# One main tile per group of 128 edges, edge tables built inside the projection, rows normalized on GpSimd and ScalarE, and filler transposes in the edge phase of a graph layer

## The chip, the cores and the metric

One NeuronCore of a Trainium2 chip runs the whole program in one launch. The metric is the device time of that launch in microseconds (us). The engines are named as the profile names them: PE is TensorE (PEld its weight loads), DVE is VectorE, ACT is ScalarE, POOL is GpSimd, SP is SyncE.

## The reference, cut to what matters

6250 nodes with 256 features, 200000 edges sorted by destination. A graph attention layer, a linear attention layer and a mixture of experts follow each other:

```
xn = layernorm(x)
xl = xn @ W;  a_src, a_dst = per-head products of xl (8 heads of 32)
logits = leaky_relu(a_src[src] + a_dst[dst])       # edges, and one self loop per node
alpha = softmax of logits over the edges of one dst
gnn = layernorm(sum over edges of alpha * xl[src] into dst) * gamma + beta
mix = linear attention(xn): rmsnorm, q k v, context, w_out, rmsnorm
x = x + gnn + mix;  x = x + experts(layernorm(x))  # two chosen experts for all nodes
```

`dst` is sorted, `src` is not: the sum needs one gathered row of `xl` (264 floats: 256 features and 8 logits) for each edge.

## The kernel before, in words

Nodes are cut into T = 49 tiles of 128 (the last has 106), edges into GR = 1563 groups of 128. The destinations of a group mostly lie in one node tile; at 48 boundaries between tiles a group reaches into two. The kernel works on *pairs* of a group and a tile, PAIRS = 1563 + 48 = 1611, padded to QUADS * 4 = 1616, four pairs to a quad (QUADS = 404), four quads to a turn of the loop (101 turns).

`pair_tables` (L102) builds the tables first: DMAs copy `src` and `dst` into `edges_dram` by groups, small DMAs fetch the first and last `dst` of each group, VectorE counts how many groups lie below each tile (L250 to L278) and makes for each pair its tile (`tile_f`) and its group (`row_i`), GpSimd gathers the groups by pair (L219), TensorE turns them (L323) and ScalarE writes `src_idx` and `dst_loc`. VectorE makes the weights `w_xl`, `w_qk` on the way. The Block ends, and `project` (L328) begins: for each of 49 tiles TensorE transposes the normalized rows (L484), ScalarE copies the high part (L510), VectorE makes the low part (L436), TensorE makes six products (L498), ScalarE copies the result to `acc` and `node_logit` (L525, L526). Tiles are taken by sevens; VectorE also makes the statistics (L412) and the seven normalized rows (L430) of the next seven, and signals `s_xn` once for all of them. SP stores each seven into `xl_dram` and waits for all stores at the end of the Block.

`edge_phase` (L529) runs the 404 quads. For quad q with u = q mod 4: ScalarE copies four indices (L760), GpSimd issues four gathers of 128 rows into `rows` (L673), ScalarE makes one-hot matrices from `dst_loc` (L778, L782), TensorE transposes them (L1138), ScalarE copies them out (L765), TensorE fetches the node logits by them (L1145), VectorE makes the edge logits (L958 to L967), ScalarE the exponentials (L769, L770), VectorE scales the gathered rows, two pairs at a time (L973), TensorE sums each pair into a bank (L1155), and VectorE adds that to the accumulator of the pair's tile (L979), whose number it loads from `pair_tile`. The rows buffer holds four quads; GpSimd gathers quad q + 4 when the four sums of quad q are done. At the ends of quads other work is put in by turn, in the order of `segments`: self loops (3 turns), rows of the attention projection (25), key parts, key maximum (3), keys (7), queries (7), context, mix (25), norms, rest (25), and four turns with nothing. `combine` and `experts` follow in Blocks of their own.

```
pool.wait_ge(s_sum, q * 4 + 4)
pool.wait_ge(s_idx, q + (U + 1))
pool.sem_inc(s_fence, 1)
gather(u)
```

Of the kernel before, what the change touches and what calls it, by code (L numbers as in the profile page):

```python
# [12 lines left out]
ALU = mybir.AluOpType  # L13
# [19 lines left out]
GE = P  # L33
GR = -(-E // GE)
PAIRS = GR + T - 1
NOWHERE = T * P
U = 4
QUADS = -(-PAIRS // (4 * U)) * U
PC = -(-(QUADS * 4 + 16) // P)
MH, MD = 4, 32  # L40
# [14 lines left out]
def gps_layer(nc, x, src, dst, W, att_src, att_dst, gnn_bias, gnn_gamma, gnn_beta, w_qkv, mem_kv, w_out, b_out,  # L55
              g_out, g_pre, Wr, br, W1, b1, W2, b2, ffn_gamma, ffn_beta, xl_dram, edges_dram,
              pair_dram, out):
# [6 lines left out]
    with top:  # L64
# [8 lines left out]
        with ExitStack() as attention:  # L73
# [5 lines left out]
            ones_bf = sa("ones_bf", [P, P], BF16)  # L79
# [5 lines left out]
            with ExitStack() as projection:  # L85
                sp, _ = alloc(projection)
                w_xl = sp("w_xl", [P, 2, 2, QKV0], F32R)
                xin = sp("xin", [P, 2, SUP, D])
                mv = sp("mv", [P, T, 2])
                pair_tables(nc, dst, src, edges_dram, pair_dram, ident, iota_row, ones, ones_bf, src_idx, dst_loc,  # L90
                            pair_tile, x, W, att_src, att_dst, w_qkv, g_pre, w_xl, w_qk, xin, mv, acc,
                            bank)
                project(nc, x, w_xl, xin, mv, row_scale, row_shift, row_again, rnorm, xl_dram, acc, node_logit, qkv,
                        ident, bank)
            edge_phase(nc, x, w_qk, row_scale, row_shift, row_again, rnorm, mem_kv, w_out, b_out, g_out, gnn_beta, xl_dram, acc,
# [6 lines left out]
def pair_tables(nc, dst, src, edges_dram, pair_dram, ident, iota_row, ones, ones_bf, src_idx, dst_loc, pair_tile,  # L102
                x, W, att_src, att_dst, w_qkv, g_pre, w_xl, w_qk, xin, mv, acc, bank):

    full = E // GE
    rest = E - full * GE
    with ExitStack() as ctx:  # L110
        def sb(name, shape, dt=F32):
            return ctx.enter_context(nc.sbuf_tensor("pt_" + name, shape, dt))

        def sem(name):
            return ctx.enter_context(nc.semaphore(name))

        pad = sb("pad", [1, 4 * GE], I32)
# [3 lines left out]
        first_i = sb("first_i", [P, 2 * PC], I32)  # L121
        first_f = sb("first_f", [P, 2 * PC])
        start_i = sb("start_i", [P, T + 1], I32)
        start_f = sb("start_f", [P, T + 1])
        below = sb("below", [P, 2 * PC, T + 1], BF16)
        group_count = sb("group_count", [P, 2, T + 1])
        count = sb("count", [P, T])
        one_t = sb("one_t", [P, T])
        base = sb("base", [P, T + 1])
        shift = sb("shift", [P, T])  # L130
        step = sb("step", [P, T])
        pair_i = sb("pair_i", [P, PC], I32)
        pair_f = sb("pair_f", [P, PC])
        reached = sb("reached", [P, PC, T])
        product = sb("product", [P, PC, T])
        tile_f = sb("tile_f", [P, PC])
        tile_i = sb("tile_i", [P, PC], I32)
        tile_node = sb("tile_node", [P, PC])
        row_f = sb("row_f", [P, PC])
        row_i = sb("row_i", [P, PC], I32)  # L140
        group = sb("group", [P, PC, 2 * GE], I32)

        whole, taken, buffers = flat(acc[:]), 0, []
        for n, width in ((PC, 2 * GE), (2, QKV0 + 3 * MHID), (2, D), (4, D)):
            buffers.append(whole[:, taken:taken + n * width].rearrange("p (n w) -> p n w", n=n))
            taken += n * width
        group_f, w, att, att_w = buffers
        gp = sb("gp", [P, 2])
        bn = sb("bn", [P, SUP, 6])
        s_w, s_x = sem("s_w"), sem("s_x")  # L150
        s_group = [sem(f"s_group{c}") for c in range(PC)]
        s_iota, s_pad, s_edges, s_first = sem("s_iota"), sem("s_pad"), sem("s_edges"), sem("s_first")
        s_below, s_counts, s_row, s_table = (sem("s_below"), sem("s_counts"), sem("s_row"),
                                                      sem("s_table"))
        s_pt, s_gf, s_tr, s_idx, s_chain = sem("s_pt"), sem("s_gf"), sem("s_tr"), sem("s_idx"), sem("s_chain")
        block = ctx.enter_context(nc.Block())
        COPIES = 8

        @block.sync
        def _(sp):  # L160

            sp.dma_start(edges_dram[0:full, 0:GE], src[0:full * GE].rearrange("(r w) -> r w", w=GE)).then_inc(s_edges, 16)
            sp.dma_start(edges_dram[0:full, GE:2 * GE], dst[0:full * GE].rearrange("(r w) -> r w", w=GE)).then_inc(s_edges, 16)
            sp.dma_start(edges_dram[full:full + 1, 0:rest], src[full * GE:E].rearrange("(r w) -> r w", r=1)).then_inc(s_edges, 16)
            sp.dma_start(edges_dram[full:full + 1, GE:GE + rest], dst[full * GE:E].rearrange("(r w) -> r w", r=1)).then_inc(s_edges, 16)
            sp.wait_ge(s_pad, 2)
            sp.dma_start(edges_dram[full:full + 1, rest:GE], pad[0:1, 0:GE - rest]).then_inc(s_edges, 16)
# [1603 lines left out]
```

## Time and profile before

| | us |
|---|---|
| median of 3 runs (lowest, highest) | 2625.84 (2615.47, 2635.03) |
| the profiled execution, and its span | 2627.35, 2625.5 |
| PE busy, share of the span | 2180.7, 83% |
| DVE busy | 1817.4, 69% |
| ACT busy | 1501.7, 57% |
| POOL busy | 1682.0, 64% |
| 1616 gathers of L673 on POOL | 1538.5 busy, 617.1 idle before them |

A line of the profile names an engine, a line of the kernel and what is written and read; busy time counts only execution, so the time that an engine takes to issue its next instruction is idle time in it, with the releaser "issue". The span is cut by the stages: tables to about 42 us, projection to 124, edge phase to 2207, then `combine` and `experts`.

### The profile page before, as it was taken

How to read it: one execution, taken by the hardware profiler on the slowest of the kernel's cores; microseconds unless marked ns; L12 is line 12 of the kernel's file. 1: busy time of each engine (PE TensorE's matmuls, PEld its weight loads, DVE VectorE, ACT ScalarE, POOL GpSimd, SP SyncE). 2: the span in 40 equal slices, each digit the busy share in tenths (PEclk: the TensorE clock that was granted, in tenths of full speed). 3: DMA queues.
4: the chain of work that ended last, by engine and by line, in shares of the span. 5: the costliest groups of instructions: out<-in, count | busy, mean ns of one | idle time of the engine just before them, and what ended most of it. 6: DMA issues, size and time to landing. Idle time of an engine off the chain costs nothing. (4 is left out here: it accounts for less than half of the span.)

```text
span 2625.5 us, 52523 instructions
## 1 busy us (share of the span) xinstructions
PE 2180.7 (83%) x11332; PEld 1723.9 (66%) x11333; DVE 1817.4 (69%) x5311; ACT 1501.7 (57%) x4532; POOL 1682.0 (64%) x1826
## 2 busy tenths in 40 slices
PE   3678888888888888888888888888888885579998
PEld 3666666666666666666766676656666663579997
DVE  6677666666677777766666666777777767955655
ACT  2546666666545655566666665565655653345553
POOL 2067777777767777777777777777777775722220
PEclk9979999999978988889889887898888887579999
DMA  4434444444333333333334333444444432010001
GB/s 124 157 100 119 121 120 125 120 121 121 109 90 97 105 106 106 107 106 108 107 105 109 107 107 110 118 120 123 121 120 118 118 108 51 0 41 15 29 15 42
DMA packets 124210, 258.96 MB, mean 99 GB/s; under 512 B 34426, under 2 KB 71493, under 8 KB 124134
## 3 DMA queue, kind: packets, MB, share of 16 engines
q0 software_dynamic: 78192, 220.24, 31.3%
q1 hardware_dynamic: 39830, 35.02, 4.3%
q10 hardware_dynamic: 6112, 2.77, 0.4%
q8 instruction: 38, 0.62, 0.1%
q14 instruction: 38, 0.31, 0.0%
HBM read 244.91 MB, written 14.61 MB: 99 GB/s over the span
## 5 line engine op out<-in xcount | busy, mean ns | idle before, releaser
L673 POOL DMA_INDIRECT ed_rows<-xl_dram,ed_idx x1616 | 1538.5, 952 | 617.1 <-issue 456.9
L1155 PE MATMUL bank<-ed_rows,ed_hot 128*128 128x264 f32 x3232 | 1088.5, 462 | 285.7 <-DVE acc L979 284.7
L1155 PEld LDWEIGHTS bank<-ed_rows,ed_hot 128*128 128x128 f32 x3232 | 603.3, 215 | 505.2 <-DVE acc L979 375.0
L979 DVE TENSOR_TENSOR acc<-acc,bank 128x264 f32 x1616 | 690.0, 427 | 159.7 <-PE bank L1155 117.5
L973 DVE TENSOR_TENSOR ed_rows<-ed_rows,bank 128x512 f32<-128x512 f32 x808 | 551.7, 683 | 356.7 <-issue 274.3
L765 ACT COPY ed_hotT<-bank 128x512 f32<-128x512 f32 x404 | 236.4, 585 | 708.7 <-PE bank L1138 708.7
L1145 PEld LDWEIGHTS bank<-node_logit,ed_hotT 128*128 128x128 f32 x3232 | 449.8, 212 | 138.9 <-issue 127.8
L778 ACT ACTIVATE ed_apart<-iota_row,dst_loc 128x128 f32<-128x128 f32 x1616 | 516.6, 395 | 0.3
L1145 PE MATMUL bank<-node_logit,ed_hotT 128*128 x3232 | 466.6, 278 | 5.4
L1138 PE MATMUL bank<-ident,ed_hot 128*128 128x128 f32 x1616 | 286.7, 307 | 7.9 <-ACT ed_hot L782 7.4
L1138 PEld LDWEIGHTS bank<-ident,ed_hot 128*128 128x128 f32 x1616 | 234.1, 161 | 81.3 <-ACT ed_hot L782 22.3
L782 ACT ACTIVATE ed_hot<-ed_apart 128x512 f32<-128x512 f32 x404 | 254.5, 630 | 12.8
L1478 POOL TENSOR_TENSOR ex_y<-ex_y,ex_b2r 128x256 f32<-128x256 f32 x49 | 34.6, 738 | 217.9 <-PE bank L1703 168.2
L1716 PE MATMUL bank<-ex_yT,ex_w 128*128 128x512 f32 (+1 forms) x672 | 152.8, 373 | 5.3 <-DVE ex_w L1594 5.3
L1727 PE MATMUL bank<-ex_w,ex_hT 128*128 128x256 f32 x1176 | 147.2, 281 | 1.1 <-DVE ex_hT L1536 1.1
L1727 PEld LDWEIGHTS bank<-ex_w,ex_hT 128*128 128x128 f32 x1176 | 145.2, 188 | 3.4 <-DVE ex_hT L1536 1.6
L958 DVE TENSOR_TENSOR ed_logit<-ed_rows,bank 128x32 f32<-128x32 f32 x404 | 73.9, 183 | 102.7 <-DMA ed_rows<-xl_dram,ed_idx 98.9
L1657 ACT ACTIVATE ex_hT<-bank,ex_b1c 128x512 fp32r<-128x512 f32 (+1 forms) x112 | 71.2, 636 | 118.9 <-PE bank L1716 118.5
L1716 PEld LDWEIGHTS bank<-ex_yT,ex_w 128*128 128x128 f32 x672 | 118.9, 190 | 18.3 <-issue 5.6
L1536 DVE TENSOR_TENSOR ex_hT<-bank,ex_hT 128x512 fp32r<-128x512 f32 (+1 forms) x112 | 69.6, 622 | 87.4 <-ACT bank L1658 85.9
L769 ACT ACTIVATE bank<-ed_logit 128x32 f32<-128x32 f32 x404 | 76.8, 190 | 91.5 <-DVE ed_logit L967 90.9
L1349 PE MATMUL bank<-cb_mv,acc 128*128 128x1 f32 (+1 forms) x196 | 42.9, 353 | 54.7 <-DVE cb_shift L1268 54.7
(261 smaller groups left out, 1789.7 us busy)
## 6 DMA issues: line engine op xcount, KB each, us to landing
ed_rows<-xl_dram,ed_idx POOLq DMA_INDIRECT x1616
ed_base<-in_x SPq DMA_DIRECT2D x48, 256.0 KB
xl_dram<-acc SPq DMA_DIRECT2D x6, 924.0 KB
out<-ex_res SPq DMA_DIRECT2D x6, 896.0 KB
xin<-in_x SPq DMA_DIRECT2D x4, 896.0 KB, 7.1
xin<-in_x ACTq DMA_DIRECT2D x2, 896.0 KB, 10.6
ex_w_in<-in_L_ffn_W SPq DMA_DIRECT2D x2, 512.0 KB, 4.1
ex_res<-in_L_ffn_W SPq DMA_DIRECT2D x2, 512.0 KB, 5.4
```

The costliest lines, as they stand in the source:

```text
L673: nc.gpsimd.indirect_dma_start(out=rows[:, m, :], out_offset=None, in_=xl_dram, in_offset=bass.IndirectOffsetOnAxis(ap=idx[:, m:m + 1], ax ...
L765: nc.scalar.copy(hotT[:, u % 2, :], bank[2 + u % 2][:]).then_inc(s_hotT, 1)
L769: nc.scalar.activation(edge_weight(u), logit[:, u % 2, :, :], ACT.Exp).then_inc(s_exp, 1)
L778: done = nc.scalar.activation(apart[:, k, :], iota_row[:], ACT.Square, bias=dst_loc[:, ds(q * 4 + k, 1)])
L782: nc.scalar.activation(hot[:, u, :, :], apart[:], ACT.Relu, bias=1.0, scale=-1.0).then_inc(s_hot, 1)
L973: V.tensor_tensor(f, f, w.unsqueeze(3).to_broadcast([P, 2, H, C]), ALU.mult).then_inc(s_scaled, 1)
L979: V.tensor_tensor(into, into, bank[m % 2][:, 0:ROW], ALU.add).then_inc(s_added, 1)
L1138: last = nc.tensor.transpose(bank[2 + u % 2][:, k * P:(k + 1) * P], hot[:, u, k, :], ident[:])
L1145: last = nc.tensor.matmul(bank[4 + u % 2][:, 2 * H * k:2 * H * (k + 1)], hotT[:, u % 2, k * P:(k + 1) * P], node_logit[:, ds(tiles[k], 1), ...
L1155: nc.tensor.matmul(bank[m % 2][:, 0:ROW], hot[:, u, m, :], rows[:, 4 * u + m, :], start=True, stop=True).then_inc(s_sum, 1)
L1716: done = nc.tensor.matmul(unit_bank(h, n), w1[:, wp, n // FC, k, (n % FC) * P:(n % FC + 1) * P], row_T(yp, h, k), start=(k == 0 and m == 0 ...
L1727: done = nc.tensor.matmul(tile_bank(t), hT[:, hp, ef, g * P:(g + 1) * P], w2[:, wp, ef // FC, ef % FC, :], start=(ef == 0 and m == 0), sto ...
```

## The change

- **Tables.** A group now belongs to one *main* tile, that of its 64th edge, so the main pairs are the groups in their order (QUADS = 391 + 12 = 403). The 48 boundary pieces stand apart in the last quads (u = 3) of the twelve turns 48 to 59, "mixed" turns, which the `mix` work fills. A boundary is covered by one gather of 128 rows around it (two half groups of 64 edges), used for two pairs, one for each tile: such a quad issues two gathers for four pairs. In it VectorE scales one row buffer at a time, both sums read the same buffer, and the node logits of the two pairs are added in TensorE.
- **Front.** `pair_tables` and `project` become one Block, `front`. `src` and `dst` are loaded straight into SBUF by groups, `edges_dram` and the gathers of L219 go. The first rows of `x` are loaded first. Tile numbers come from a shift by 7; the boundaries are counted by VectorE and a small matmul, their half groups gathered by GpSimd. All of it is placed between the tiles of the projection, as are the turned chunks (one every third tile from tile 9), `w_qk` and the norms.
- **Rows.** Of each seven tiles GpSimd normalizes five and ScalarE two, each signalled by itself, into a ring of eight; VectorE keeps the statistics. `xin` has three buffers in place of two.
- **Stores.** The Block no longer waits for the stores of `xl`; the gathers and the first write to `acc` by ScalarE wait for `s_xls`.
- **Filler.** In every quad, except in turns of attention rows and in the last three, TensorE makes four transposes of the identity after the other work, which nobody reads (`keep_clock`).

The diff, cut to its core:

```
-PAIRS = GR + T - 1
-QUADS = -(-PAIRS // (4 * U)) * U
+EXTRAS = (T - 1) // 4
+HALF_X = (T - 1) // 2
+QUADS = -(-GR // 4) + EXTRAS
+LAST_QUADS = (QUADS - 1) % U + 1
...
+            sp.dma_start(xin[:, 0, 0:3, :], node_rows(x, 0, 3, P)).then_inc(s_xa, 16)
+            sp.dma_start(xin[:, 0, 3:SUP, :], node_rows(x, 3, SUP, P)).then_inc(s_xb, 16)
+            sp.wait_ge(s_ready, 1)
+            for kind, edges in ((1, dst), (0, src)):
+                part = slice(kind * GE, (kind + 1) * GE)
+                sp.dma_start(group[:, 0:whole, part], edges[0:whole * P * GE].rearrange("(c p w) -> p c w", p=P, w=GE)
+                             ).then_inc(s_group, 16)
...
+                    nc.gpsimd.tensor_scalar(xn[:, t % XNS, :], xin[:, s % XS, g, :], mv[:, t, 0:1],
+                                            row_scale[:, t:t + 1], ALU.subtract, ALU.mult).then_inc(s_xnp, 1)
...
+                    nc.gpsimd.tensor_scalar(group_f[:, c, GE:], group[:, c, GE:], -1.0, tile_node[:, c:c + 1], ALU.mult,
+                                            ALU.add).then_inc(s_dstf, 1)
...
+            def tile_numbers():
+                dve.wait_ge(s_group, 16 * 6)
+                link(V.tensor_scalar(tile_i[:], group[:, :, GE + GE // 2 - 1], 7, None, ALU.arith_shift_right))
...
+            link(V.tensor_copy(w_xl[:, 0, :, :], w[:, :, 0:QKV0]))
+            V.tensor_tensor(w_xl[:, 1, :, :], w[:, :, 0:QKV0], w_xl[:, 0, :, :].bitcast(F32), ALU.subtract
+                            ).then_inc(s_wxl, 1)
...
+                if t == 0:
+                    tile_numbers()
+                elif t == 4:
+                    boundaries()
+                elif t == 5:
+                    boundary_counts()
+                elif t == COUNT_AT + 1:
+                    boundary_pieces()
+                elif t in (13, 18, 19):
+                    attention_weights((13, 18, 19).index(t))
+                elif t == PICK_AT + 3:
+                    extra_rows()
...
+                nc.scalar.activation(xn[:, t % XNS, :], xin[:, s % XS, g, :], ACT.Identity, bias=row_shift[:, t:t + 1],
+                                     scale=row_scale[:, t:t + 1]).then_inc(s_xna, 1)
...
-            def gather(u):
-                for k in range(4):
+            def gather(u, mixed=False):
+                for k in (0, 2) if mixed else range(4):
...
+            pool.wait_ge(s_xls, STORES)
             pool.wait_ge(s_idx, U)
...
-            def scale(q, u, a):
-                r = rows[:, 4 * u + 2 * a:4 * u + 2 * a + 2, :]
+            def scale(q, u, a, mixed=False):
+
+                n = 1 if mixed else 2
+                r = rows[:, 4 * u + 2 * a:4 * u + 2 * a + n, :]
...
+            def keep_clock(u):
+
+                for k in range(4):
+                    nc.tensor.transpose(bank[2 + u % 2][:, k * P:(k + 1) * P], ident[:], ident[:])
...
-                nc.tensor.matmul(bank[m % 2][:, 0:ROW], hot[:, u, m, :], rows[:, 4 * u + m, :], start=True, stop=True
+                row = m - m % 2 if mixed else m
+                nc.tensor.matmul(bank[m % 2][:, 0:ROW], hot[:, u, m, :], rows[:, 4 * u + row, :], start=True, stop=True
                                  ).then_inc(s_sum, 1)
...
                     side(kind, j, u)
+                    if ahead(last, u, 3) and kind not in ("first rows", "rows", "last rows"):
+                        keep_clock(u)
```

## Rows read from the trace of the kernel before

**Rows 1.** Busy time by stage, from 48.5 us; the first line names the columns.

```profile
core 0: us, PE busy (x) PEld busy (x) DVE busy (x) ACT busy (x) POOL busy (x), PEclk, DMA share, GB/s
48.50:124.90 76.40, 53.00 (x388) 49.50 (x386) 53.10 (x193) 37.03 (x158) 0.01 (x1) 0.96 0.46 147
124.90:2207.60 2082.70, 1780.18 (x8734) 1349.72 (x8734) 1461.66 (x4255) 1262.54 (x3998) 1538.52 (x1616) 0.89 0.41 111
2207.60:2625.50 417.90, 337.44 (x2154) 318.06 (x2154) 275.44 (x766) 192.95 (x347) 129.73 (x189) 0.85 0.07 23
```

**Rows 2.** Row gathers (L673) by stretch: POOL busy (count), PEclk, DMA share, GB/s.

```profile
124.90:211.90 87.00, 60.82 (x64) 0.76 0.38 105
211.90:712.30 500.40, 378.37 (x400) 0.99 0.45 121
712.30:786.70 74.40, 45.94 (x48) 0.73 0.33 90
786.70:1099.30 312.60, 234.97 (x240) 0.86 0.38 104
1099.30:1604.00 504.70, 378.26 (x400) 0.88 0.40 108
1604.00:1628.60 24.60, 15.26 (x16) 0.72 0.33 89
1628.60:2132.90 504.30, 379.50 (x400) 0.88 0.43 120
```

**Rows 3.** VectorE's adds: idle before and its releasers, 211.9 to 712.3 us.

```profile
L979 DVE TENSOR_TENSOR acc<-acc,bank 128x264 f32 x398 | 169.9, 427 | 15.0 <-PE bank L1155 3.7
L958 DVE TENSOR_TENSOR ed_logit<-ed_rows,bank 128x32 f32<-128x32 f32 x99 | 18.3, 185 | 48.8 <-DMA ed_rows<-xl_dram,ed_idx 48.5
```

**Rows 4.** The same two groups, 1099.3 to 1604 us.

```profile
L979 DVE TENSOR_TENSOR acc<-acc,bank 128x264 f32 x401 | 171.3, 427 | 48.2 <-PE bank L1155 38.9 <-issue 0.2
L958 DVE TENSOR_TENSOR ed_logit<-ed_rows,bank 128x32 f32<-128x32 f32 x100 | 18.3, 183 | 26.8 <-DMA ed_rows<-xl_dram,ed_idx 24.9 <-PE bank L1145 1.7
```

**Rows 5.** TensorE in order of time, near 1250 us: half clock and full clock.

```profile
1250.48 1.14 PE L1155 MATMUL bank<-ed_rows,ed_hot 128*128 128x264 f32 x4
...
1251.45 0.60 PE L1138 MATMUL bank<-ident,ed_hot 128*128 128x128 f32 x4
...
1255.11 1.68 PE L1145 MATMUL bank<-node_logit,ed_hotT 128*128 x8
...
1256.63 2.11 PE L1155 MATMUL bank<-ed_rows,ed_hot 128*128 128x264 f32 x4
...
1258.53 1.06 PE L1138 MATMUL bank<-ident,ed_hot 128*128 128x128 f32 x4
```

**Rows 6.** In order of time: start, one bubble and end of the projection.

```profile
48.52 0.80 PE L498 MATMUL bank<-w_xl,pj_xnT 128*128 128x272 f32 x2
...
99.89 0.44 PE L484 MATMUL bank<-ident,pj_xn 128*128 128x128 f32 x2 [2.63 <-DVE pj_xn L430]
...
118.85 0.38 ACT L525 COPY acc<-bank 128x264 f32<-128x264 f32 x1 [0.30 <-PE bank L498]
...
124.89 0.94 POOL L673 DMA_INDIRECT ed_rows<-xl_dram,ed_idx  x1 [86.61 <-ACT ed_idx L760]
```

**Rows 7.** Groups of the first 124.5 us, shapes kept apart.

```profile
L436 DVE TENSOR_TENSOR pj_xnT<-bank,pj_xnT 128x256 fp32r<-128x256 f32 x49 | 20.6, 421 | 18.2 <-ACT pj_xnT L510 18.0
...
L412 DVE BATCH_NORM_STATS2 pj_bn<-xin 128x6 f32<-128x256 f32 x42 | 14.8, 411 | 0.0
...
L250 DVE TENSOR_TENSOR pt_below<-pt_first_f,pt_start_f 128x1300 bf16<-128x1300 f32 x1 | 1.5, 1511 | 0.0
```

**Rows 8.** Groups from 2207.6 to 2330 us that work on 128x256 rows.

```profile
L1308 POOL TENSOR_TENSOR cb_mixed<-acc,cb_graph_bias 128x256 f32<-128x256 f32 x49 | 33.7, 729 | 17.1 <-DMA cb_graph_bias<-in_L_gnn_bias 16.7
...
L1332 ACT ACTIVATE cb_mixed<-cb_mixed,cb_shift,cb_mv 128x256 f32<-128x256 f32 x49 | 24.8, 588 | 12.3 <-DVE cb_shift L1268 12.3
```

**Rows 9.** DMA issues up to 135 us: KB each, median us to landing.

```profile
xin<-in_x ACTq DMA_DIRECT2D x2, 896.0 KB, 10.6
```

More of the change, by code:

```diff
@@ L328, in project @@
[L328 to L346 removed]
+        counts = sb("counts", [P, 2, 2])
@@ L347, in project @@
+        (s_node, s_srcf, s_dstf, s_tr, s_src, s_dst, s_below, s_counts, s_half, s_extra, s_extraf, s_xtr, s_xsrc, s_xdst,
+         s_list, s_table, s_away, s_warm) = (
+            sem(n) for n in ("node", "srcf", "dstf", "tr", "src", "dst", "below", "counts", "half", "extra", "extraf",
+                             "xtr", "xsrc", "xdst", "list", "table", "away", "warm"))
+        s_x = [sem(f"x{n}") for n in range(XS)]
         block = ctx.enter_context(nc.Block())
@@ L349, in project, with chunk_at @@
         PARTS = ((LOW, HIGH), (HIGH, LOW), (HIGH, HIGH))
+        CHUNK0 = 9
+        ACT_TILES = (0, 3)
+        POOL_TILES = tuple(g for g in range(SUP) if g not in ACT_TILES)
+        COUNT_AT, PICK_AT, XTRA_AT = 7, 36, 47
+        def chunk_at(t):
+            c, r = divmod(t - CHUNK0, 3)
+            return c if r == 0 and 0 <= c < PC else None
         def tiles(s):
@@ L796, in _, with turn @@
             exps(0, 0)
-            def turn(i, kind, j, last=False):
-                for u in range(U):
+            def turn(i, kind, j, part, last=False):
+                for u in range(quads(last)):
                     q = i * U + u
@@ L802, in turn @@
                         copy_indices(q + U, u)
-                    if not (last and u > 0):
+                    if ahead(last, u, 3):
                         if not (kind == "self loops" and u == 0):
@@ L1007, in _, with turn @@
             links[0] = -LINKS
-            edge_logits(0, 0, 0, 0, lambda n: None)
+            edge_logits(0, 0, 0, 0, BEFORE, lambda n: None)
             dve.wait_ge(s_self_w, 1)
             scale_self(0)
-            def turn(i, kind, j, last=False):
+            def turn(i, kind, j, part, last=False):
                 links[0] = 0
                 begin = kind == "self loops"
-                for u in range(U):
+                for u in range(quads(last)):
                     q = i * U + u
-                    end = last and u == U - 1
+                    end = not ahead(last, u, 1)
+                    shared = part == MIXED and u == U - 1
                     if u % 2 == 0:
```

724 lines of the change are left out of this document (414 added, 310 removed).

## The prediction

> **What bounds the kernel now.** I read the stages first, then the gathers by stretch, then what VectorE waits for, and last the projection in order of time. Of 2625.5 us of span the edge phase takes 2083, `combine` and `experts` 418, and what lies ahead of the first gather 125 [rows 1]. In the edge phase no engine looks full by its busy time: PE is busy 1780 of 2083, DVE 1462, POOL 1539 [rows 1]. The reader must look at the rate of the gathers instead. From 211.9 to 712.3 us there are 400 of them in 500.4 us, 1.25 us each, of which 0.95 is busy and 0.30 is issue, and from 1099.3 to 1604 and from 1628.6 to 2132.9 it is nearly the same, 1.26 us each [rows 2]. So POOL's issue of gathers is the bound in most turns: 16 gathers, 20.0 us a turn. What the stretches take beyond 1.25 us a gather is small and easily listed: 7.0, 0.4, 14.4, 12.6, 4.7, 4.6 and 4.3 us, 48.0 in all [rows 2]. In those stretches DVE or the chain through PE is late instead, where self loops, key parts, keys or norms are put in.
>
> How near the next bound lies is seen from DVE's waits. In the 25 turns from 211.9, DVE waits 48.5 us for gathered rows and 3.7 for sums of PE [rows 3]; the clock is 0.99 [rows 2]. In the 25 turns from 1099.3 it waits 24.9 for gathered rows and 38.9 for sums [rows 4], at a clock of 0.88 [rows 2]. At half clock four sums take 2.11 us against 1.14 and four transposes 1.06 against 0.60 [rows 5]. So the lower clock costs DVE some 1.5 us a turn, most of which POOL's rate hides.
>
> **Front, part by part.** The first product of the projection starts at 48.52 us, the last copy-out at 118.85, the first gather at 124.89 [rows 6]. The change removes all that stands ahead of the projection but the loads of `x` and `W`, the statistics and `w_xl`. Seven tiles of `x` (896 KB) landed 10.6 us after issue, with other loads beside them [rows 9]; now they are first on SP at about 1 us, in two pieces, and I take 9 us for the second. Behind it on DVE come seven statistics and their aggregates (about 1.8 beyond the landing of the first piece), the product with the attention vectors, its reduction and the two parts of `w_xl`, together about 4.5 by groups of L412's size and twice it (0.41 us for 128x256) [rows 7], and one transpose, copy and low part, about 1. First product: 16 us, between 14 and 20. Gain 32.
>
> The projection takes 70.3 us from first product to last copy-out [rows 6]. Every seven tiles PE waits 2.63 us for the seven normalized rows of DVE [rows 6]. The change takes these from DVE. What DVE keeps: 49 low parts 20.6, 42 statistics 14.8 [rows 7], aggregates, reciprocals and shifts about 9; and it takes over 13 copies of chunks at 0.3, the comparisons with 48 boundaries and their count (three operations, about 3.2 by the 1.51 of 1300 elements) [rows 7], the `w_qk` steps 2.3, and some 35 small ones at 0.2, about 16 in all. That is 60.5 us; with waits for ScalarE I take 64. ScalarE gets 14 rows at 0.59 and GpSimd 35 rows, for which the nearest row is a two-operand add of the same size, 0.73 [rows 8]: 3.7 us for each five, against some 9 for seven tiles, so hidden beside DVE. If it were above 1.7 each, it would be the bound. The waits of the transposes are now for single rows, behind which products of later tiles are queued on PE. Table DMAs go past SP's stores after the third seven; SP waits there for `s_node` and `s_half`, which are long raised, and the stores queued behind wait for a DMA round trip. DVE waits for all of `src` and `dst` at tile 0, with low parts queued behind; by the 10.6 us of a load they land near 20 us [rows 9], so this can cost up to 4. Last copy-out: 16 + 64 = 80. From there to the first gather it is 6.0 us now [rows 6]; the gather still waits for the last store, so I keep 6, and take nothing for the stores that no longer end the Block. The gathers then start at 86 instead of 124.9: gain 39. Bounds: 52.5 if PE, which is busy 53.0 of this stretch [rows 1], is the only limit and the start is 14 (14 + 53 + 5.5 = 72.5); 27 if the present pace stays and the start is 20 with the last 6 (20 + 70 + 6 = 96, less 1).
>
> **One quad fewer.** 403 quads for 404, four gathers: 5.0 us [rows 2].
>
> **Shared gathers.** In twelve turns 14 gathers do for 16: POOL then needs 17.5 us a turn for 20.2 now (504.7 / 25) [rows 2]. What is late next is DVE. Its turn without the wait for rows is 20.2 - 24.9 / 25 = 19.2, and without the wait for sums (38.9 / 25 = 1.6) it would be 17.6 [rows 4]; two scales of half the size save about 0.5 together. So the turn is 18.7 at the present clock and 17.5, POOL's bound, at full clock: a gain of 1.5 or 2.7 a turn, 18 or 32 us. With the clock mostly full I take 28. The lower bound of the gain is 6, if the bursts of four DMAs and the 1.6 us in which DVE loads tile numbers leave it no room.
>
> **Filler.** 76 turns get 16 transposes more. They add 0.60 us a quad at full clock, 1.06 at half [rows 5]. They stand where PE waits for the next scaled rows, ahead of the next sums; PE's own work is 4.85 us a quad at half clock (2.11 + 1.06 + 1.68) [rows 5]. If they raise the clock to what the turns of attention rows have, 0.99, the waits for sums go to nearly nothing, as in [rows 3]. Where a stretch is beyond POOL's rate I let the gain be the smaller of the excess and the waits: of the 48.0 us about 29 could go (self loops 4, key parts and maximum 5, keys to context 11, mix 4, norms 2, rest 3). I take 20. Bounds: 29, and a loss of 5.
>
> Here a rule speaks against the change. The row: transposes of PE are found in every stretch of the edge phase, and their duration follows the clock [rows 5], which does not say whether they hold it up; the stretch with full clock has full products beside them. The Trainium skill, TensorE: Matmul & The Clock Gate, Part 4, PE-mode transpose, says that the full clock does not engage for transpose-mode. By that rule the filler gives nothing, which is the first rival below.
>
> **The sum.** 39 + 5 + 28 + 20 = 92 us. 2627.35 - 92 = 2535, in terms of the profiled execution, which lies 1.5 us above the median of 2625.84. `combine` and `experts` are not touched.
>
> **The rivals.** (1) *The filler's transposes leave the clock where it is.* Then the 20 are gone and the shared gathers give 18: 39 + 5 + 18 = 62, 2565 us. For it: PE is already busy 0.85 of the edge phase (1780 of 2083) with transposes in it, and still loses clock [rows 1]. Against it: the turns of attention rows, with twelve products and four transposes more a turn, have 0.99. (2) *GpSimd or the group load is the bound of the projection.* At 1.5 us a row and its 13 chunks beside it, seven tiles take some 10, as now: only the start is gained, 28 for 39, and 2546 us. For it: no GpSimd operation with two scalars is in the trace; against it: POOL is idle there now [rows 1]. (3) *The shared gathers do not shorten the mixed turns*, since DVE's next quad is late anyway: 6 for 28, 2557 us. Against it are the 24.9 us of waits for rows [rows 4]. (4) *Slower than before: the filler makes PE the bound.* At half clock a quad of PE is 4.85 + 1.06 = 5.9 us against POOL's 5.0; over the 304 quads with filler, all at half clock, 304 x 0.9 = 274 us, and the end is 2627 - 72 + 274 = 2829. The ring of four quads evens it out, so it decides only when the mean quad passes 5.0 + 72 / 304 = 5.24. With 4.4 at full clock (DVE's turn of 17.6) that is a half-clock share of (5.24 - 4.4) / 1.5 = 56%; now it is 24% (clock 0.88) [rows 2].
>
> **How the numbers follow.** Forecast 2535 with 46%; rival 1, 26%; rival 2, 13%; rival 3, 8%; rival 4, 2%; the front quicker still (52 for 39, 2522), 5%. The range: low 2510 (52 + 5 + 30 + 29 = 116 would be 2511), high 2575 (rival 1 with a front of 30, 2574, before some scatter of runs). All but rival 4 are faster by more than 26 us, which is 1%, about what a measurement of this kernel can tell from no change: 95% faster, 3% within 1%, 2% slower.
>
> **What would show it.** First product near 16 us, first gather near 86; tiles of the projection about 1.3 us apart with no bubble at each seventh; POOL's normalizing groups below 1 us. Stretches of 16 gathers stay at 20.0 us; the twelve mixed turns have 14 and take 17.5 to 18.5. Granted clock above 0.95 in the mix and rest turns and waits for sums below 10 us in 25 turns would show the filler right; 0.88 or less is rival 1, and a turn beyond 20.5 in the rest stretch is rival 4. The forecast is wrong if DVE in the front is held by the group load beyond tile 0, or if GpSimd's rows come late.

## The result, and the profile after

The changed kernel takes 2583.41 us (median of 4 runs, 2581.0 to 2586.21) against 2627.15 for the kernel before (median of 4 runs too): a ratio of 0.9833, 95% interval 0.9807 to 0.9859. The forecast of 2535 and its range up to 2575 promised too much. The profiled execution is 2584.83 us with a span of 2583.0, so it is 42.5 us below that of before, where the sum had 92.

I cut both traces at the same points of the loop, the last logit operation of the first quad of a turn. These times, in us, are worked out from the starts of those operations:

| stretch (turns) | before | after |
|---|---|---|
| start to first gather | 124.9 | 98.6 |
| self loops (3) | 71.3 | 76.5 |
| rows (25) | 500.7 | 501.4 |
| key parts (2), key maximum (1) | 70.5 | 73.8 |
| keys (7) | 150.5 | 144.4 |
| queries, context (8) | 164.2 | 165.1 |
| mix turns that are mixed (12) | 242.7 | 232.1 |
| other mix turns (13) | 262.0 | 259.1 |
| norms, rest (26) | 528.9 | 527.0 |

The front gave 26.3 us, the missing quad 5.0, the twelve mixed turns 10.6, and the other turns next to nothing, with gains and losses among them. Each column is one execution, so a small difference between two stretches says little: the 25 turns of rows, which none of the runs below changes, took 497.2 to 501.9 us in them, and the six keys turns with their filler 123.1 to 128.1.

First, the projection of the kernel after. The beginning, from the timeline (start, duration, engine, line, the wait ahead in brackets):

```profile
16.78 1.03 PE L583 MATMUL bank<-fr_w_xl,fr_xnT 128*128 128x272 f32 x3
...
93.32 0.38 ACT L644 COPY acc<-bank 128x264 f32<-128x264 f32 x1 [0.81 <-PE bank L583]
...
98.62 1.41 POOL L820 DMA_INDIRECT ed_rows<-xl_dram,ed_idx  x1 [9.23 <-DMA xl_dram<-acc]
```

The first product is at 16.8 us (forecast 16), but the last copy-out is at 93.3 (forecast 80): the 49 tiles take 76.5 us, more than the 70.3 of before [rows 6]. The groups of that stretch (busy, mean ns, idle time ahead and who ended it) say what is late:

```profile
L305 POOL TENSOR_SCALAR fr_xn<-fr_xin,fr_mv,row_scale 128x256 f32<-128x256 f32 x33 | 41.5, 1264 | 21.5 <-DVE row_shift L360 16.5 <-issue 5.0
L536 PE MATMUL bank<-ident,fr_xn 128*128 128x128 f32 x94 | 20.6, 305 | 14.7 <-ACT fr_xn L608 6.4 <-POOL fr_xn L305 5.5 <-DVE fr_xnT L366 2.7
...
L597 ACT ACTIVATE row_scale<-row_scale 128x7 f32<-128x7 f32 x6 | 1.3, 209 | 9.5 <-DVE row_scale L353 9.5
```

A row on GpSimd costs 1.26 us, not 0.73 [rows 8], yet GpSimd itself waits 16.5 us, so it is not the pace. ScalarE, which works in order, stands still for 9.5 us before its square roots, with the copies of other tiles queued behind. And one wait is of another kind, seen in POOL's timeline beside PE's:

```profile
60.02 1.10 POOL L325 DMA_INDIRECT qkv<-in_src,fr_half_i  x1 [0.20 <-issue]
61.42 0.91 POOL L325 DMA_INDIRECT qkv<-in_src,fr_half_i  x1 [0.30 <-issue]
62.64 0.90 POOL L325 DMA_INDIRECT qkv<-in_dst,fr_half_i  x1 [0.30 <-issue]
63.84 0.90 POOL L325 DMA_INDIRECT qkv<-in_dst,fr_half_i  x1 [0.31 <-issue]
64.79 1.25 POOL L305 TENSOR_SCALAR fr_xn<-fr_xin,fr_mv,row_scale 128x256 f32<-128x256 f32 x1
...
66.09 0.69 PE L536 MATMUL bank<-ident,fr_xn 128*128 128x128 f32 x2 [4.53 <-POOL fr_xn L305]
```

The four gathers of boundary pieces stand ahead of the row that PE waits for, 4.53 us.

Then the edge phase. Stretches of the kernel after: self loops, six keys turns, the mixed turns, the rest turns (window; then busy us and count of PE, PEld, DVE, ACT, POOL; granted clock; DMA share; GB/s):

```profile
106.20:182.70 76.50, 61.70 (x272) 50.83 (x272) 52.53 (x130) 32.19 (x106) 49.05 (x53) 0.73 0.34 92
757.90:881.10 123.20, 106.46 (x664) 84.89 (x664) 97.14 (x261) 76.88 (x228) 94.22 (x93) 1.00 0.37 102
1106.80:1338.90 232.10, 207.71 (x1226) 168.93 (x1225) 150.98 (x481) 154.56 (x517) 159.88 (x170) 0.96 0.36 98
1583.30:2067.70 484.40, 422.83 (x2308) 326.85 (x2306) 358.95 (x1056) 290.38 (x910) 363.08 (x383) 0.93 0.43 119
```

The clock rose from 0.86 and 0.88 [rows 2] to 0.93 and more, in the self loops it did not. In the mixed turns VectorE's groups are:

```profile
L1138 DVE TENSOR_TENSOR acc<-acc,bank 128x264 f32 x193 | 82.4, 427 | 37.7 <-PE bank L1322 33.3
L1132 DVE TENSOR_TENSOR ed_rows<-ed_rows,bank 128x512 f32<-128x512 f32 (+1 forms) x96 | 59.1, 616 | 43.6 <-issue 30.8 <-ACT bank L925 12.7
...
L1115 DVE TENSOR_TENSOR ed_logit<-ed_rows,bank 128x32 f32<-128x32 f32 x48 | 8.6, 180 | 0.6 <-DMA ed_rows<-xl_dram,ed_idx 0.4 <-PE bank L1311 0.2
```

The wait for gathered rows is gone (0.4 us in twelve turns; it was 24.9 in 25 [rows 4], and 11.5 in these same twelve). The wait for sums did not go with the rise of the clock: 33.3 us in twelve turns, 2.8 a turn, where it had been 1.6 at the lower clock [rows 4]. A mixed turn takes 19.3 us and not 17.5. In the same turns TensorE waits 23.6 us for VectorE's adds, which free the banks that the next sums go into, so each of the two engines waits for the other in turn:

```profile
L1322 PE MATMUL bank<-ed_rows,ed_hot 128*128 128x264 f32 x384 | 115.5, 423 | 23.6 <-DVE acc L1138 23.6
```

### The profile page after: what moved, and what is told of

Read it like the earlier page. It is cut to its first block and busy times, and to the rows that moved or that the text cites. A ratio compares the mean times of both kernels' runs of the same rounds, so it can differ in the third digit from the quotient of the medians.

```text
span 2583.0 us, 54832 instructions
## 1 busy us (share of the span) xinstructions
PE 2206.8 (85%) x12496; PEld 1780.3 (69%) x12497; DVE 1787.6 (69%) x5255; ACT 1509.9 (58%) x4534; POOL 1698.6 (66%) x1837
## 5 line engine op out<-in xcount | busy, mean ns | idle before, releaser
L820 POOL DMA_INDIRECT ed_rows<-xl_dram,ed_idx x1588 | 1514.8, 954 | 547.6 <-issue 455.6
L1322 PE MATMUL bank<-ed_rows,ed_hot 128*128 128x264 f32 x3224 | 1020.6, 439 | 248.0 <-DVE acc L1138 244.1
L1322 PEld LDWEIGHTS bank<-ed_rows,ed_hot 128*128 128x128 f32 x3224 | 561.2, 202 | 450.2 <-DVE acc L1138 336.4
L1132 DVE TENSOR_TENSOR ed_rows<-ed_rows,bank 128x512 f32<-128x512 f32 (+1 forms) x806 | 543.0, 674 | 346.1 <-issue 280.4
L921 ACT COPY ed_hotT<-bank 128x512 f32<-128x512 f32 x403 | 236.3, 586 | 673.5 <-PE bank L1298 673.4
L1311 PEld LDWEIGHTS bank<-node_logit,ed_hotT 128*128 128x128 f32 x3224 | 417.1, 199 | 135.8 <-issue 128.0
L1311 PE MATMUL bank<-node_logit,ed_hotT 128*128 x3224 | 436.4, 268 | 5.9 <-DVE ed_rows L1132 0.4
L1298 PE MATMUL bank<-ident,ed_hot 128*128 128x128 f32 x1612 | 267.7, 293 | 5.0 <-ACT ed_hot L938 4.5
L1298 PEld LDWEIGHTS bank<-ident,ed_hot 128*128 128x128 f32 x1612 | 218.9, 153 | 68.1 <-ACT ed_hot L938 16.6
L1304 PE MATMUL bank<-ident 128*128 128x128 f32 x1200 | 197.6, 291 | 0.0
L1304 PEld LDWEIGHTS bank<-ident 128*128 128x128 f32 x1200 | 157.9, 153 | 3.7 <-issue 1.0
```

The lines of the kernel that those rows point to most:

```text
L820: nc.gpsimd.indirect_dma_start(out=rows[:, m, :], out_offset=None, in_=xl_dram, in_offset=bass.IndirectOffsetOnAxis(ap=idx[:, m:m + 1], ax ...
L921: nc.scalar.copy(hotT[:, u % 2, :], bank[2 + u % 2][:]).then_inc(s_hotT, 1)
L1132: V.tensor_tensor(f, f, w.unsqueeze(3).to_broadcast([P, n, H, C]), ALU.mult).then_inc(s_scaled, 1)
L1298: last = nc.tensor.transpose(bank[2 + u % 2][:, k * P:(k + 1) * P], hot[:, u, k, :], ident[:])
L1304: nc.tensor.transpose(bank[2 + u % 2][:, k * P:(k + 1) * P], ident[:], ident[:])
L1311: last = nc.tensor.matmul(bank[4 + u % 2][:, 2 * H * to:2 * H * (to + 1)], hotT[:, u % 2, k * P:(k + 1) * P], node_logit[:, ds(tiles[k], 1 ...
```

## The experiments

All ratios are against the kernel before, measured on the same chip. The changed kernel's own is 0.9833. Not all kernels ran on the same chip, so two of them are compared by their ratios, of which 0.001 is 2.6 us; the difference of their medians is given beside it. Line numbers are those of each kernel.

**No filler.**

```
-                    if ahead(last, u, 3) and kind not in ("first rows", "rows", "last rows"):
-                        keep_clock(u)
```

> The changed kernel without the filler's transposes; all else stays. Theory A (the filler raises the clock but stands ahead of the sums on TensorE, and the two cancel): the clock of the mix and rest stretches falls from 0.96 and 0.94 to about 0.88, self loops and key parts give back the 8 us that they got longer (72.0 us for three self-loop turns back to 67), keys and key maximum get 6 longer, and the whole is within 6 us of the changed kernel, 2578 to 2590. Theory B (the filler does give most of the 20 us of the forecast and the shared gathers alone fell short): this kernel is 15 to 25 us slower than the changed one, about 2600 to 2608, and its mixed turns go above 20 us.

Measured: 2598.48 us, ratio 0.9886 (0.9859 to 0.9913), 15 us above the changed kernel by the medians and 14 by the ratios, at a clock of 0.883 over the span for 0.924. Self loops 71.2 us, key parts 47.5, keys 128.3 for six turns (123.2), mixed turns 246.5, rest 487.9 (484.4). The same four stretches as above:

```profile
106.20:177.30 71.10, 55.49 (x225) 42.96 (x225) 52.28 (x130) 31.59 (x105) 48.19 (x52) 0.74 0.36 98
747.60:875.90 128.30, 108.26 (x572) 86.60 (x570) 96.79 (x261) 76.11 (x227) 93.68 (x95) 0.88 0.37 100
1100.50:1347.00 246.50, 214.33 (x1035) 171.01 (x1035) 151.58 (x481) 152.67 (x516) 160.42 (x170) 0.85 0.34 93
1595.40:2083.30 487.90, 407.15 (x1922) 307.84 (x1921) 359.26 (x1056) 290.19 (x912) 363.72 (x383) 0.86 0.43 119
```

So theory A falls for the total, and holds for the self loops and key parts. By these two executions the filler gives 14.4 us in the mixed turns, 5.1 in keys, 3.5 in rest, and costs 5.3 in self loops and 2.9 in key parts, at a clock that is nearly the same there with and without it (0.73 and 0.74, 0.80 and 0.79). The 5.1 in keys is no more than the scatter: another kernel with the same filler in keys, the one with the mixed turns unfilled, took 128.1. The 246.5 us of the mixed turns are also more than the 242.7 of the kernel before: by these two executions, without filler the shared gathers shorten nothing.

In the rest turns the filler did not end VectorE's waits for sums, and the waits for rows grew. Without filler first, then the changed kernel:

```profile
L1138 DVE TENSOR_TENSOR acc<-acc,bank 128x264 f32 x385 | 164.1, 426 | 39.1 <-PE bank L1322 31.5
L1115 DVE TENSOR_TENSOR ed_logit<-ed_rows,bank 128x32 f32<-128x32 f32 x96 | 17.3, 180 | 9.0 <-DMA ed_rows<-xl_dram,ed_idx 9.0
```

```profile
L1138 DVE TENSOR_TENSOR acc<-acc,bank 128x264 f32 x385 | 164.0, 426 | 32.9 <-PE bank L1322 24.1 <-issue 0.2
L1115 DVE TENSOR_TENSOR ed_logit<-ed_rows,bank 128x32 f32<-128x32 f32 x96 | 17.4, 182 | 17.5 <-DMA ed_rows<-xl_dram,ed_idx 17.1
```

**Filler in the mix and rest turns only, not in the mixed ones.**

```
+ ... kind in ("mix", "last mix", "rest", "last rest") and part != MIXED:
```

> The filler stands only in the mix and rest turns that have all 16 gathers, where the gathers set the pace, and not in self loops, key turns, queries, norms or the twelve mixed turns. Theory A (filler ahead of the sums costs where VectorE is late, and is hidden where the gathers are): self loops and key parts go back to 67 and 49 us, the mixed turns get shorter than 19.27 us each, and the total is 5 to 15 us below the changed kernel. Theory B (the clock that the filler holds up is what the mixed and key turns live on): those turns get longer, by 0.5 us or more each, and the total is 5 to 15 us above it.

Measured: 2577.79 us, ratio 0.9832 (0.9796 to 0.9869), but from two groups of runs: 2564.88 and 2569.41 at clocks of 0.912 and 0.910, 2586.17 and 2586.45 at 0.905 and 0.906. The profile is of the quickest. Its self loops are back at 71.9 us, and its mixed turns take 225.2 us, 18.8 each, at a clock of 0.95 without filler of their own. VectorE's waits for sums there are 26.2 us, against 33.3 with the filler at 0.96:

```profile
L1138 DVE TENSOR_TENSOR acc<-acc,bank 128x264 f32 x193 | 82.4, 427 | 30.2 <-PE bank L1322 26.2
```

So at nearly the same clock a mixed turn without the filler ahead of the sums was 0.6 us shorter. This is one execution, and the same mixed turns came out differently in another kernel below (the mixed turns without filler); the total alone decides nothing, and neither theory is shown.

**The scale chain begun two tiles earlier.**

```
-                    elif g == 3:
-                        scale(s + 1)
+                    elif g == 1:
+                        scale(s + 1)
```

(with the statistics, ScalarE's square root and its two rows moved by as much)

> In the projection the statistics, the scale and shift and ScalarE's normalized rows of the next seven tiles are begun two tiles earlier; the number of instructions stays. Theory A (the latency of the chain statistics, square root, reciprocal, normalized row is what TensorE waits for at each seven tiles): of the 28.8 us that the transposes wait for normalized rows most go, the projection takes 58 to 65 us for 76.5, and the total is 10 to 18 us less. Theory B (GpSimd's 1.27 us a row with its copies of chunks, or the load of VectorE and ScalarE, bounds the projection): the waits move to low and high parts and the projection stays above 72 us, less than 5 us in the total.

Measured: 2580.14 us, ratio 0.9826 (0.9809 to 0.9842). Theory A fails as stated and theory B holds: the products of the last tile start at 94.2 us against 92.3, and the first gather is at 100.5. The transposes wait 0.5 us for ScalarE's rows instead of 6.4, but now 8.7 for low parts: ScalarE waits 13.2 us (9.5) ahead of its square roots, and everything queued behind it is late:

```profile
L533 PE MATMUL bank<-ident,fr_xn 128*128 128x128 f32 x94 | 20.9, 308 | 12.6 <-DVE fr_xnT L366 8.7 <-POOL fr_xn L305 3.2 <-ACT fr_xn L605 0.5
...
L594 ACT ACTIVATE row_scale<-row_scale 128x7 f32<-128x7 f32 x6 | 1.3, 209 | 13.2 <-DVE row_scale L353 13.2
```

Starting earlier without leaving a gap between the hand-overs moves the stall.

**All four pieces gathered.**

```
-                        gather(u, mixed and u == U - 1)
+                        gather(u)
```

(and the counts in `landed`)

> The mixed quads gather all four pieces again (two of them are not used), so that GpSimd has 16 gathers in these twelve turns too; the half-size scales and everything else stay. It prices the shared gathers alone. Theory A (VectorE and TensorE set the mixed turns at 19.3 us, and without sharing GpSimd's 20.0 to 20.2 does): twelve turns at 20.2 for 19.27, 9 to 12 us slower than the changed kernel. Theory B (the mixed turns are not at GpSimd's pace at all): less than 4 us slower.

Measured: 2585.07 us, ratio 0.9846 (0.9828 to 0.9864). The mixed turns take 240.3 us, 20.0 each, 8.2 more than with sharing. The total differs by 1.7 by the medians and 3 by the ratios, which is within their intervals; other stretches of this execution were shorter (rows 497.2, key maximum 20.7). So the total is as theory B has it, and the stretch comes near theory A's 9. VectorE in the mixed turns:

```profile
L1134 DVE TENSOR_TENSOR acc<-acc,bank 128x264 f32 x193 | 82.4, 427 | 20.6 <-PE bank L1318 15.4
...
L1111 DVE TENSOR_TENSOR ed_logit<-ed_rows,bank 128x32 f32<-128x32 f32 x48 | 8.8, 184 | 22.2 <-DMA ed_rows<-xl_dram,ed_idx 22.2
```

Beside the rows of after: sharing took 21.8 us of waits for rows away, and 17.9 us of waits for sums came in their place.

**Piece gathers behind the last row of a seven.**

```
-                if t == PICK_AT - SUP:
+                if t == 4 * SUP - 1:
```

> In the projection the four gathers of boundary pieces on GpSimd stand behind the last normalized row of a seven (tile 27) instead of behind the first (tile 29); nothing else is changed. Theory A (GpSimd's queue is in order, and these four, 60.02 to 64.74 us in the changed kernel, hold up the normalized rows that TensorE waits 4.53 us for): that wait goes, the first gather of the edge phase comes 4 to 5 us earlier, and so does the end. Theory B (the projection is held by the chain of VectorE and ScalarE at each seven, and the wait only moves): less than 1.5 us.

Measured: 2579.34 us, ratio 0.9823 (0.9807 to 0.984), the first gather at 98.5 us as before it (98.6). Between the products of tiles 27 and 28 there are 2.2 us instead of 6.1, but between 26 and 27 now 3.7 instead of 1.0, and the second seven of this execution took 1.8 longer, in a projection with a clock of 0.91 for 0.93. Theory B: there was no gap in GpSimd's queue that four gathers of 1.2 us fit into.

**No filler in self loops and key parts.**

```
+ ... and kind not in (..., "self loops", "more self loops", "last self loops", "key parts", "more key parts"):
```

> The filler is left out of the three self-loop turns and the two turns of key parts only. Theory A (there it does not hold up the clock, 0.73 and 0.80 with it and 0.74 and 0.79 without, and only adds TensorE work ahead of the sums): self loops take 71 us for 76.5, key parts 47.5 for 50.3, the mixed turns stay at 19.3 each and the total is 6 to 9 us below the changed kernel. Theory B (the turns behind them need the clock that it builds up): key maximum and keys get longer by as much and the total stays.

Measured: 2576.79 us, ratio 0.9816 (0.9799 to 0.9832), 6.6 below the changed kernel by the medians and 4.5 by the ratios, whose intervals overlap; self loops 71.3, key parts 47.5, keys still 123.2 at a clock of 0.99, mixed turns 233.7. Theory A, by the stretches: they give 8.0 us where the filler went, and lose nothing behind it. TensorE's sums in the self loops show no less idle time here, but VectorE waits 4.1 us for them where the changed kernel waits 8.8. First the changed kernel, then this one:

```profile
L1138 DVE TENSOR_TENSOR acc<-acc,bank 128x264 f32 x45 | 19.2, 427 | 10.6 <-PE bank L1322 8.8
```

```profile
L1138 DVE TENSOR_TENSOR acc<-acc,bank 128x264 f32 x45 | 19.2, 427 | 5.7 <-PE bank L1322 4.1
```

**Half the filler.**

```
-                for k in range(4):
+                for k in range(2):
```

(in `keep_clock`)

> The filler has two transposes a quad instead of four, in the same turns. Theory A (the clock needs all four; what the filler gives comes from the clock): the clock of mixed, mix and rest turns falls to about 0.90 and the total lies between the kernel with the filler and the one without, 2588 to 2595. Theory B (two are enough to hold the clock, and the other two only delay the sums): clock 0.94 or more in these stretches, self loops about 73.5 us, mixed turns near 18.8 us, and a total of 2570 to 2578.

Measured: 2592.26 us, ratio 0.9871 (0.9834 to 0.9909), clock 0.899. The total lies between none and four, as theory A has it. The stretches differ: mixed turns 233.7 us at 0.94, as with all of it, keys 132.2 at 0.89 and rest 488.8 at 0.88, no better than with none (128.3 and 487.9).

**A chain with slack, and the pieces moved.**

```
+                    elif g == 0:
+                        link(statistics(s + 1, 5, SUP))
+                        moments(s + 1)
+                    elif g == 2:
+                        scale(s + 1)
...
+                if g == 1 and 0 < s < NS - 1:
+                    deviations(s + 1)
```

> As the kernel with the piece gathers moved, and the chain that makes the next seven's scale is begun two tiles earlier with a tile of slack at each hand-over: statistics end at the first tile of a seven, the square root stands behind ScalarE's copies of the second, reciprocal and shift at the third, ScalarE's rows at the fourth and fifth (the first seven keeps its order). Theory A (in the changed kernel ScalarE waits 17.5 us ahead of its square roots, with the copies of other tiles queued behind, and that is the stall of some 3 us at each seven): ScalarE's wait falls below 5 us, and the first gather comes 8 to 14 us earlier than in the kernel with the piece gathers moved alone. Theory B (VectorE's work per tile or GpSimd's 1.27 us a row is the pace): less than 3 us.

Measured: 2575.35 us, ratio 0.9808 (0.9792 to 0.9825). ScalarE waits 3.8 us ahead of its square roots (8.7 with the pieces moved alone), and the first gather is at 93.6 us, 4.9 earlier than with the pieces moved alone. That lies between the two theories: theory A's 8 were not reached, because two queues are late next. One is GpSimd's (TensorE waits 2.42 us for a row behind the piece gathers). The other is SP's: the load of the last seven of `x` had stood behind the table's round trip.

```profile
71.47 0.43 DVE L343 BATCH_NORM_STATS2 fr_bn<-fr_xin 128x6 f32<-128x256 f32 x1 [4.44 <-DMA fr_xin<-in_x]
```

**All of it, with both queues put right.** This kernel has the chain with slack and no filler in self loops and key parts. The first pair of lines is SP's table round trip, the second GpSimd's piece gathers.

```
-                if s == 2:
+                if s == 3:
-                if t == PICK_AT - SUP:
+                if t in (3 * SUP - 1, 4 * SUP - 1):
```

> The version that the runs so far point to: filler left out of self loops and key parts; the scale chain of the projection with slack; the piece gathers two behind the last row of the third seven and two behind that of the fourth; and SyncE's table round trip one seven later, behind the load of the last seven of x, which came late in the run before (4.44 us). Theory A (each of these waits ends where it is seen and the gains add: 7 of the filler's place, 5 of the chain, 4.4 and some 2 of the queues): first gather near 88 us and a total of 2566 to 2571. Theory B (the projection's waits move to the next one in line, as they did with the piece gathers alone): first gather not below 92.5, total 2570 to 2574.

Measured: 2577.97 us (5 runs), ratio 0.9803 (0.9782 to 0.9823), the lowest ratio of all, though its interval overlaps with those of the kernels before it. The first gather is at 89.6 us, 9.0 earlier than in the changed kernel, and the products of the last tile start at 81.7 instead of 92.3: from the fifth seven on a seven takes 8 us, where it took 10.4 before the change. The projection's two groups:

```profile
L305 POOL TENSOR_SCALAR fr_xn<-fr_xin,fr_mv,row_scale 128x256 f32<-128x256 f32 x33 | 40.1, 1223 | 11.7 <-DVE row_shift L360 6.7 <-issue 5.0
...
L542 PE MATMUL bank<-ident,fr_xn 128*128 128x128 f32 x94 | 19.6, 293 | 5.2 <-DVE fr_xnT L366 2.3 <-ACT fr_xn L614 1.2 <-POOL fr_xn L305 1.2
```

GpSimd's rows cost the same 1.22 us and hold up PE for only 1.2 us in all. (Some of the gain is the clock, 0.97 in this projection for 0.93: the products took 51.1 us where they took 53.5.) The totals are scattered along with the clock over the span: 2569.31 and 2567.47 at 0.922, 2577.97 to 2580.92 at 0.912 to 0.917. So the front is 9 us better by the trace, near theory A's first gather at 88; the median total lies above the figures of both theories, and with this scatter the median of five cannot show the gain.

**The mixed turns without filler.**

```
+ ... and part != MIXED:
```

(added to the condition of the kernel without filler in self loops and key parts)

> As the kernel without filler in self loops and key parts, with the filler left out of the twelve mixed turns too; it tells whether the mixed turns need the filler themselves or live on the clock that the turns ahead of them leave. Theory A (the clock falls once the filler stops, as in the kernel without any): clock in the mixed stretch about 0.85, a turn above 20 us, and the total 12 us or more above that of the kernel that keeps it there, 2588 or more. Theory B (the clock stays, as in the profiled run with filler in mix and rest turns alone, and the transposes no longer stand ahead of the sums): 18.8 us a turn, total 2568 to 2572.

Measured: 2590.58 us, ratio 0.9857 (0.9842 to 0.9872); mixed turns 236.3 us, 19.7 each, at a clock of 0.90. The total is as theory A has it, 14 us above the kernel that keeps this filler by the medians and 11 by the ratios. The place is not: the mixed turns are only 2.6 us longer than there (233.7 at 0.96), while keys (128.1 for 123.2) and key maximum (24.3 for 20.5), whose filler is the same in both, make up most of the rest. So the run does not show that the mixed turns need filler of their own; the clock fell there without it, from 0.96 to 0.90, at a small price.

**Neither filler nor sharing.**

```
-                        keep_clock(u)
...
-                        gather(u, mixed and u == U - 1)
+                        gather(u)
```

> The changed kernel with neither filler nor shared gathers (the mixed quads gather all four pieces, two unused; their scales stay at half size): what is left is the front and one quad less. With the runs that lack one of the two it completes a table of four. Theory A (the front gives 26, the quad 5, and sharing is worth nothing at the lower clock since TensorE's sums and not the gathers are late there): 2594 to 2600, the same as the kernel without filler, and its mixed turns 20.2 to 20.6 us as with sharing. Theory B (sharing is worth its 8 us of the stage at either clock): 2604 or more, mixed turns 21 us.

Measured: 2596.17 us, ratio 0.9876 (0.9859 to 0.9892), mixed turns 245.6 us at a clock of 0.86. Theory A. The table of four, in us of the median (ratio):

| | four gathers | shared |
|---|---|---|
| no filler | 2596.2 (0.9876) | 2598.5 (0.9886) |
| filler | 2585.1 (0.9846) | 2583.4 (0.9833) |

By itself, sharing gives nothing; in the filled kernel 2 to 3 us of the total, within the intervals, and 8 of the stretch. The filler gives 8 us with four gathers (11 by the medians) and 14 with shared ones (15).

**Twelve gathers in a mixed turn.** The mixed quads gather nothing and work on stale rows, so the sums of the boundary pieces are left out.

```
-                for k in (0, 2) if mixed else range(4):
+                for k in () if mixed else range(4):
```

> Leaves work out: the mixed quads gather no rows at all and work on what lies in their buffer, so that GpSimd has 12 gathers in each of the twelve mixed turns for 14; the filler and everything else stay. It asks whether the gathers still have any part in the 19.3 us of a mixed turn. Theory A (the round of VectorE, TensorE and ScalarE sets these turns once two gathers are gone, which is why 14 gathers, 17.5 us of GpSimd, gave 19.3): the mixed turns stay at 19.0 to 19.5 us, VectorE's waits for sums stay at 30 us in the stretch, and the total is within 4 us of the changed kernel. Theory B (the turn is still bound to the rate and the landing of the gathers, with a lag of some 2 us): about 17 us a turn, and a total 20 us or more below.

Measured: 2577.76 us, ratio 0.9812 (0.9777 to 0.9847), and the mixed turns take 235.6 us, 19.6 each, as with 14 gathers. VectorE waits 37.1 us for sums and not at all for rows:

```profile
L1138 DVE TENSOR_TENSOR acc<-acc,bank 128x264 f32 x193 | 82.5, 428 | 41.2 <-PE bank L1322 37.1
L1132 DVE TENSOR_TENSOR ed_rows<-ed_rows,bank 128x512 f32<-128x512 f32 (+1 forms) x96 | 59.2, 617 | 43.6 <-issue 30.8 <-ACT bank L925 12.7
```

Theory A in the main, though the turn, the waits for sums and the total (5.5 us below the changed kernel by the ratios, in a stretch that did not get shorter) are each somewhat outside its figures; theory B's 17 us a turn is refuted. From 14 gathers down it is not the gathers that set the turn but the round between VectorE and TensorE, with ScalarE's exponentials in it, at some 19.3 to 19.6 us at this clock with filler.

## Why the prediction was wrong

The kernel got faster, by 42.5 us and not by 92. Step by step:

- **First product at 16 us**: right (16.8). **One quad fewer, 5.0**: kept as the price of four gathers; no run varied it.
- **"For the 49 tiles 64 us"**: this step failed, by 12.5 us; they took 76.5, and with them the gain of the front, 26.3 for 39, fell below even its lower bound of 27 (its own sum, 20 + 70 + 6 less 1, comes to 28). I had added up VectorE's work, and of that there was less than I said, 53.6 us for 60.5; the 3.5 for waits was the term that was too small. Of SP's queue I had seen the table's round trip, but only the stores behind it, not the load of `x`; the four gathers in GpSimd's I had not priced at all. What the runs showed in its place are three waits in order: ScalarE's square root with other tiles' copies behind it, four gathers of pieces on GpSimd ahead of a needed row, and, once those were mended, a load of `x` behind a DMA round trip on SP. Mended together, the last tile's products start 10.5 us earlier. Rival 2 named GpSimd's rate. The rate was mispriced, 1.26 us for 0.73, but at nearly the same rate the mended kernel waits 1.2 us for its rows: the order of the queues, not the rate, was the cost.
- **From the last copy-out to the first gather, 6 us**: 5.3 (93.3 to 98.6).
- **Shared gathers 28**: this step failed. Measured 8 in the stretch, 2 to 3 in the total, and nothing without filler. The failing term is "without the wait for sums it would be 17.6". I had treated the waits for sums as the price of the low clock. They are slack of a round: VectorE scales, TensorE sums, VectorE adds. When the gathers no longer hold VectorE back, it catches up with TensorE and waits there instead, 33.3 us in twelve turns at a clock of 0.96, and 15.4 when the same kernel gathers all four pieces. Part of the round may be the filler, which stands in TensorE's queue ahead of the sums: the one execution with a clock of 0.95 and no filler there had 26.2 us of these waits and 18.8 us a turn. Rival 3 was the right mechanism with 8%; its 6 us is what the stretch nearly showed.
- **Filler 20**: the clock rose as forecast, but the step from there failed: the waits for sums were to "go to nearly nothing, as in [rows 3]". In the rest turns they were 31.5 us without filler and 24.1 with it, at clocks of 0.86 and 0.93, and the waits for rows grew from 9.0 to 17.1. The size is 8 to 14 us by the ratios of the table of four (11 to 15 by the medians). Its place was not foreseen either: 14.4 of it lies in the mixed turns, and in rest, where I expected 3, it gave 3.5. My lower bound of a loss came true locally, 8 us in self loops and key parts. There the clock stayed at 0.73 and 0.80 with it, and the transposes stood in TensorE's queue ahead of the sums that VectorE waits for.
- **Rival 1, the clock stays**: refuted. The clock over the span went from 0.883 without to 0.924 with the filler, and in the six keys turns from 0.88 to 1.00. The Trainium skill, TensorE: Matmul & The Clock Gate, Part 4, PE-mode transpose, has the full clock not engage for transpose-mode. In this kernel, whose added work is nothing but transposes against an identity, between other matmuls, the measurement speaks otherwise and decides.
- **Rival 4, PE the bound**: no stretch of the rest turns went beyond 20.2 us a turn.
- Sharing was counted at its value with the full clock, 28 for 18, so filler and sharing together were to give 48; they gave 13 (2596.2 to 2583.4), or 11 by the ratios. Both gains rested on the premise that a higher clock ends the waits for sums, and that did not come.

Left open: which part of the round (the order of the sums and the filler in TensorE's queue, or the 30.8 us of issue ahead of VectorE's scales in the mixed turns, with the loads of tile numbers in it) would have to shrink for a mixed turn to reach 17.5 us. The runs without filler in the mixed turns took 18.8, 19.7 and 20.5 us a turn at clocks of 0.95, 0.90 and 0.85. Beside the 19.3 us at 0.96 with it, this suggests that the filler itself costs a mixed turn some 0.5 us and the clock that it holds up gives back more, but each is one execution, and 18.8 is still above 17.5. No run changed the order or the issue time. Open too is why the mixed turns kept a clock of 0.95 without filler in one kernel and 0.90 in another.

## What to carry to other kernels

When the bound of a loop is lifted, the waits that the next engine shows now are not its price: with the bound gone they grow, because it catches up. Take the turn with the next bound from a stretch that lacks the first, or assume no gain below it. Work put between the tiles of a pipeline costs by its place in each in-order queue, so for every added instruction, DMAs on GpSimd and SP too, name the next instruction behind it and its due time. Filler for the clock has to be priced stretch by stretch: where the clock did not rise with it, it only stood ahead of needed work and cost time, and where the clock rose, part of the gain went into other waits. A stretch of one execution can be off by several us, so a gain of that size in it is not yet a finding.

## What the runs showed of the hardware

- One `tensor_scalar` of 128x256 floats with two per-partition scalars took GpSimd 1.26 us, where a two-operand add of that size took 0.73 [rows 8]; 441 ns for 128x128 integers.
- The clock over the span was 0.883 with no filler, 0.899 with two transposes a quad and 0.924 with four. In the self loops it was 0.73 with them, and 0.73 to 0.76 in the kernels without filler there.
- Runs of one kernel differed by 10 to 20 us, often along with a clock 0.005 to 0.010 apart (2564.9 at 0.912 and 2586.5 at 0.906), but not always (2597.3 at 0.899 and 2587.2 at 0.898 with half the filler), so a gain of that size needs the trace beside the median.
